# Cross-attention layer: a new placement of the side work, one merged VectorE pair, another first and last iteration

**Profile.** The page is one execution under the profiler, slowest core; times in us unless marked ns, Lnnn a source line. Parts: engine busy times, 40 slices in busy tenths (PEclk is TensorE's granted clock), DMA queues, the critical chain, the costliest instruction groups (busy, mean ns, idle before and its releaser), DMA issues.

```text
span 437.9 us, 9780 instructions
## 1 busy us (share of the span) xinstructions
PE 379.1 (87%) x3804; PEld 207.2 (47%) x3804; DVE 315.1 (72%) x624; ACT 254.9 (58%) x350; POOL 213.0 (49%) x175
## 2 busy tenths in 40 slices
PE   7859679999999989999999999998999987878730
PEld 5425334564446545554455454654455444444310
DVE  2137746566888688886898688868888699886526
ACT  2123236666656776676666765677667664667631
POOL 6452541707452675447571785167545754153260
PEclk9979969999999999999999999999999998999885
DMA  6585462521343053603452144304350220010002
GB/s 195 102 241 137 137 196 73 191 81 53 120 145 125 7 167 132 190 3 115 139 182 60 52 167 150 122 5 171 138 180 4 75 99 30 4 49 4 1 17 79
DMA packets 28877, 45.33 MB, mean 104 GB/s; under 512 B 4256, under 2 KB 11040, under 8 KB 28832
## 3 DMA queue, kind: packets, MB, share of 16 engines
q1 hardware_dynamic: 26512, 39.47, 28.8%
q0 software_dynamic: 1008, 3.67, 2.4%
q10 hardware_dynamic: 1312, 1.58, 1.4%
HBM read 13.76 MB, written 4.19 MB: 41 GB/s over the span
## 4 chain that ended last, share of the span: by engine, by line
PE 61%; ACT 13%; SPq 9%; issue 6%; DVE 5%; DMA 2%; POOL 2%; ACTq 0%; POOLq 0%; DVEq 0%
PE ps_o L880 15%; PE ps_side L788 11%; PE ps_t L849 10%; ACT probs L512 10%; PE ps_s L827 8%; PE ps_side L781 6%; SPq L280 5%; PE ps_s L857 3%; PE ps_side L805 3%; SPq L267 3%; PE ps_t L857 3%; ACT oT L519 2%; DVE block_max L649 2%; DMA stack_K<-parts_k 1%; PE ps_side L797 1%
## 5 line engine op out<-in xcount | busy, mean ns | idle before, releaser
L649 DVE TENSOR_REDUCE block_max<-ps_s 128x8 f32<-128x1024 f32 x160 | 193.8, 1220 | 63.5 <-PE ps_s L857 62.7
L512 ACT ACTIVATE probs<-ps_t 128x1024 f32<-128x1024 f32 x150 | 153.4, 1022 | 77.4 <-PE ps_t L857 76.7
L880 PE MATMUL ps_o<-probs,v_op 128*32 128x512 f32 (+3 forms) x1024 | 90.5, 448 | 4.9 <-ACT probs L512 4.9
L827 PE MATMUL ps_s<-stack_K,stack_Q 53*128 53x384 f32 (+3 forms) x512 | 81.1, 376 | 9.8 <-DMA stack_Q<-parts_q 5.1
L849 PE MATMUL ps_t<-stack_Q,stack_K 55*128 55x384 f32 (+2 forms) x480 | 70.0, 349 | 19.6 <-ACT probs L512 14.2
L827 PEld LDWEIGHTS ps_s<-stack_K,stack_Q 53*128 53x128 f32 x512 | 41.6, 189 | 67.9 <-issue 42.0
L459 POOL TENSOR_TENSOR acc<-acc,base 128x256 f32<-128x256 f32 x32 | 23.3, 728 | 74.9 <-DVE acc L692 73.8
L849 PEld LDWEIGHTS ps_t<-stack_Q,stack_K 55*128 55x128 f32 x480 | 39.6, 189 | 38.1 <-ACT probs L512 31.3
L418 POOL TENSOR_TENSOR parts_k<-proj_k,parts_k 128x512 fp32r<-128x512 f32 x14 | 17.8, 1270 | 61.8 <-ACT parts_k L537 61.8
L857 PE MATMUL ps_s<-triangle,select 64*128 64x128 bf16 (+1 forms) x680 | 46.0, 214 | 0.0
L857 PE MATMUL ps_t<-triangle,select 64*128 64x128 bf16 (+1 forms) x600 | 38.7, 208 | 0.0
(11 more groups left out here) (108 smaller groups left out, 489.8 us busy)
## 6 DMA issues: line engine op xcount, KB each, us to landing
stack_K<-parts_k SPq DMA_DIRECT2D x96, 128.0 KB, 2.8
stack_Q<-parts_q SPq DMA_DIRECT2D x90, 128.0 KB, 2.9
ctxT_sb<-in_ctxT SPq DMA_DIRECT2D x8, 512.0 KB, 3.5
x_sb<-in_x SPq DMA_DIRECT2D x8, 512.0 KB, 4.1
xT_sb<-in_xT SPq DMA_DIRECT2D x7, 512.0 KB, 3.6
out<-y POOLq DMA_DIRECT2D x7, 512.0 KB, 3.4
stack_Q<-parts_q ACTq DMA_DIRECT2D x6, 128.0 KB, 5.4
xT_sb<-in_xT ACTq DMA_DIRECT2D x1, 512.0 KB, 9.5
```

Of the source, the lines that this page charges most:

```text
L512: nc.scalar.activation(probs[:, slot:slot + 2, :], t_banks(b, j)[:], ACT.Exp, scale=SCALE).then_inc(p_ready, 1)
L649: v.tensor_reduce(dst, ps_s[n % 2][:].rearrange("p b (c k) -> p (b c) k", k=P), AX.X, ALU.max)\
L827: mm(banks[:, s, c:c + w], q_s[rows, pair, tile * P:(tile + 1) * P], k_s[rows, pair, 0:w], start=(k == 0), stop=False, skip_group_check=True)
L880: last = mm(ps_o[r * VC:(r + 1) * VC, S - w:S], v_op[b % 2][:, tile, 4 * group + r, :], probs[:, slot, c:c + w], start=(tile == 0), stop=( ...
```

**Old kernel.**

| what | value |
|---|---|
| time, median of 3 runs | 438.29 us (437.45 to 438.78) |
| the profiled execution: time, span | 439.7 us, 437.9 us |
| granted TensorE clock over the span | 0.96 of full |
| TensorE busy | 379.1 us (87%) |
| VectorE busy | 315.1 us (72%) |
| ScalarE busy | 254.9 us (58%) |
| GpSimd busy | 213.0 us (49%) |
| TensorE on the chain that ended last | 61% |

**Task.**

```python
Q = relu(x @ Wq.T + bq); K = relu(ctx @ Wk.T + bk); V = relu(ctx @ Wv.T + bv)
Qh, Kh, Vh = (split_heads(a, 16) for a in (Q, K, V))
scores = einsum('bhqd,bhkd->bhqk', Qh, Kh) / sqrt(16)
scores = where(key_mask == 0, -2**32 + 1, scores)     # keys whose row sums to 0
scores = where(causal == 0, -2**32 + 1, scores)
attn = softmax(scores) * query_mask                   # queries whose row sums to 0
out = einsum('bhqk,bhkd->bhqd', attn, Vh) merged + x
out = gamma * (out - mean) / (std(ddof=1) + 1e-8) + beta
```

**Change tried.** The table `SIDE` gives the side work other steps, `BACK` says by how many iterations an output or a maxima job lies back (the fourth output group now two, so it falls into step 0), and `HIGH`, `NORM`, `MASK_STEP`, `X_STEP` and `Y_STEPS` follow. VectorE's test of the query sums and its multiplication with the reciprocal become one operation. At the beginning the fixed rows are issued by GpSimd in halves and no longer by SyncE, other loads change queue, and VectorE makes the low part of the first queries. In the last iteration VectorE copies the outputs, normalises and scales the last batch but one, and adds the residual of the last group; GpSimd applies gamma and beta of the last batch but one ahead of the last residuals, and the last batch has its own output buffer.

```diff
...
-SIDE = {0: ("VS", 0), 1: ("M", 1), 2: ("K", 0), 4: ("O", 0), 5: ("Q", 0), 7: ("V", 0), 8: ("V", 1), 9: ("V", 2),
-        10: ("O", 1), 11: ("M", 0), 12: ("V", 3), 13: ("O", 2), 14: ("KM", 0), 15: ("K", 1), 17: ("Q", 1), 18: ("O", 3)}
-HIGH = {3: ("K", 0), 6: ("Q", 0), 16: ("K", 1), 18: ("Q", 1)}
-MASK_STEP = 12
-X_STEP = 16
-NORM = {2: 0, 3: 1, 5: 2, 6: 3, 7: 4, 8: 5, 11: 6}
-Y_STEPS = (12, 13, 14, 15)
+SIDE = {0: ("O", 3), 1: ("M", 1), 2: ("K", 0), 4: ("V", 0), 5: ("O", 0), 6: ("VS", 0), 7: ("V", 1), 9: ("V", 2),
+        10: ("O", 1), 11: ("M", 0), 12: ("Q", 0), 14: ("V", 3), 15: ("O", 2), 16: ("KM", 0), 17: ("K", 1), 19: ("Q", 1)}
+BACK = {("O", 0): 1, ("O", 1): 1, ("O", 2): 1, ("O", 3): 2, ("M", 1): 1}
+LAST_STEP = 18
+HIGH = {0: ("Q", 1, 0), 3: ("K", 0, 1), 13: ("Q", 0, 1), 18: ("K", 1, 1)}
+MASK_STEP = 14
+X_STEP = 17
+NORM = {3: 0, 4: 1, 6: 2, 7: 3, 8: 4, 12: 5, 13: 6}
+Y_STEPS = (14, 15, 17, 19)
+NORM_LAST = {2: (0, 1), 3: (2, 3), 4: (4, 5), 5: (6,)}
+Y_LAST = 5
 PV_AFTER = {2: 0, 4: 1, 0: 2}
...
         return t + 1
-    return t - 1 if job[0] == "O" or job[:2] == ("M", 1) else t
+    return t - BACK.get(job, 0)
...
         oT = [sb(f"oT{i}", [P, S], F32) for i in range(2)]
-        x_total = sb("x_total", [P, NT], F32)
-        query_mask = [sb(f"query_mask{i}", [P, NT], F32) for i in range(2)]
+        x_total = [sb(f"x_total{i}", [P, NT], F32) for i in range(2)]
         recip = sb("recip", [P, NT, 4], F32)
...
         stats = sb("stats", [P, NT, 6], F32)
-        mean = sb("mean", [P, NT], F32)
+        two_means = sb("two_means", [P, NT], F32)
         gap = sb("gap", [P, NT], F32)
...
         y = sb("y", [P, NT, D], F32)
+        y_last = sb("y_last", [P, NT, D], F32)
...
         fixed_ready = sem("fixed_ready")
-        fixed_in = [sem(f"fixed_in{i}") for i in range(2)]
+        fixed_in = [[sem(f"fixed_in{i}{hf}") for hf in range(HALVES)] for i in range(2)]
         ctx_in = sem("ctx_in")
...
+            if (t, m) == (B, LAST_STEP):
+                return ("O", GROUPS - 1), B - 1
             job = SIDE.get(m)
...
-        def fix_rows(eng, i):
+        def fix_rows(eng, i, hf):
...
                     first = s * SUB + COARSE
-                    eng.dma_start(stack[o][i][first:first + rows, :, :].bitcast(F32),
-                                  fixed[o][:].unsqueeze(1).to_broadcast([rows, PAIRS, S])).then_inc(fixed_in[i], 16)
-
-        def stack_half(eng, o, b, hf):
+                    eng.dma_start(stack[o][i][first:first + rows, hf * 4:hf * 4 + 4, :].bitcast(F32),
+                                  fixed[o][:].unsqueeze(1).to_broadcast([rows, PAIRS // 2, S])).then_inc(fixed_in[i][hf], 16)
+
+        def stack_half(eng, o, b, hf, chosen=(0, 1)):
             if b >= 2:
...
             for r, part in sorted(enumerate(K_PART if o == "K" else Q_PART), key=lambda row: row[1]):
+                if part not in chosen:
+                    continue
                 if part == 1:
...
                 else:
-                    sp.wait_ge(fixed_in[b], 4 * 16)
+                    sp.wait_ge(fixed_in[b][hf], 4 * 16)
                 for s in range(2):
...
             load_ctx(0)
-            load("V", (wv_sb[:, :, 0:D], wvT.rearrange("(c p) n -> p c n", p=P)),
-                 (bv_sb[:, 0:D], bv.partition_broadcast(P)))
-            sp.wait_ge(fixed_ready, 2)
-            fix_rows(sp, 0)
+            load_xT(0)
             stack_half(sp, "K", 0, 0)
+            stack_half(sp, "Q", 0, 0, (1,))
             stack_mask(0, 0)
...
             load_x(0)
-            fix_rows(sp, 1)
             for t in range(B + 1):
...
                     load("G", (gamma_sb[:], gamma.partition_broadcast(P)), (beta_sb[:], beta.partition_broadcast(P)))
-                if t == 0:
+                if t < B:
                     stack_maxima(t, 0)
...
                     stack_half(sp, "Q", b, 0)
-                if 1 <= t < B:
-                    stack_maxima(t, 0)
-                if b < B:
                     stack_mask(b, 0)
+                    stack_mask(b, 1)
                     if b + 1 < B:
                         load_ctx(b + 1)
-                    stack_mask(b, 1)
                     stack_half(sp, "K", b, 1)
...
                 sp.wait_ge(last_scaled, q + 1)
-                sp.dma_start(out[B - 1, q * P:(q + 1) * P, :], y[:, q, :]).then_inc(last_out, 16)
+                sp.dma_start(out[B - 1, q * P:(q + 1) * P, :], y_last[:, q, :]).then_inc(last_out, 16)
             sp.wait_ge(last_out, NT * 16)
...
                             base=NT - 1, pattern=[[0, S]], channel_multiplier=-1).then_inc(fixed_ready, 1)
+            pool.wait_ge(fixed_ready, 2)
+            fix_rows(pool, 0, 0)
             g.affine_select(out=ident[:], in_=ident[:], compare_op=ALU.not_equal, fill=1.0, base=0,
...
             pool.wait_ge(const_ready, N_CONST_POOL + N_CONST_DVE)
-            steps.done(g.memset(v_op[0][:], 0.0))
+            fix_rows(pool, 0, 1)
...
-            low("Q", 0, 0)
             value_sum(0)
+            steps.done(g.memset(v_op[0][:], 0.0))
+            low("Q", 0, 1)
             values(0)
-            low("Q", 0, 1)
+            for hf in range(HALVES):
+                fix_rows(pool, 1, hf)
             steps.done(g.memset(v_op[1][:], 0.0))
-            for t in range(B + 1):
+            for t in range(B):
                 b = t + 1
+                if t >= 1:
+                    low("Q", t, 1)
+                if t >= 2:
+                    residual(t - 2, 3)
                 if b < B:
...
                     residual(t - 1, 0)
+                    residual(t - 1, 1)
                 if b < B:
                     low("Q", b, 0)
-                if t >= 1:
-                    residual(t - 1, 1)
-                if b < B:
                     value_sum(b)
...
                     leave(t - 2)
-                if b < B:
-                    low("Q", b, 1)
-                if t >= 1:
-                    residual(t - 1, 3)
+            residual(B - 2, 3)
+            addend(B - 1)
+            residual(B - 1, 0)
+            leave(B - 2)
+            residual(B - 1, 1)
+            residual(B - 1, 2)
             pool.wait_ge(out_done, (B - 1) * 16)
...
                     act.wait_ge(norm_ready, b + 1)
-                    if b >= 1:
+                    if 1 <= b < B - 1:
                         act.wait_ge(out_done, b * 16)
-                nc.scalar.activation(y[:, q, :], acc[b % 2][:, q, :], ACT.Identity, bias=shift[:, q:q + 1],
+                nc.scalar.activation((y if b < B - 1 else y_last)[:, q, :], acc[b % 2][:, q, :], ACT.Identity, bias=shift[:, q:q + 1],
                                      scale=rstd[:, q:q + 1]).then_inc(y_ready, 1)
+            act.dma_start(w_sb["Q"][:], wqT.rearrange("(c p) n -> p c n", p=P)).then_inc(w_in["Q"], 16)
             act.dma_start(b_sb["K"][:], bk).then_inc(w_in["K"], 16)
             act.dma_start(b_sb["Q"][:], bq).then_inc(w_in["Q"], 16)
-            act.dma_start(w_sb["Q"][:], wqT.rearrange("(c p) n -> p c n", p=P)).then_inc(w_in["Q"], 16)
-            act.dma_start(xT_sb[:], xT[0].rearrange("(c p) s -> p c s", p=P)).then_inc(xT_in, 16)
+            act.dma_start(wv_sb[:, :, 0:D], wvT.rearrange("(c p) n -> p c n", p=P)).then_inc(w_in["V"], 16)
+            act.dma_start(bv_sb[:, 0:D], bv.partition_broadcast(P)).then_inc(w_in["V"], 16)
...
                 high(o, 0, 0)
-            stack_half(act, "Q", 0, 0)
+            stack_half(act, "Q", 0, 0, (0,))
             act.wait_ge(const_ready, N_CONST_POOL + N_CONST_DVE)
...
                         exponentials(b, j)
-                        if j % GROUP_STEPS == 0 and j > 0:
+                        if j % GROUP_STEPS == 0 and j > 0 and b < B - 1:
                             copy_output(b, j // GROUP_STEPS - 1)
-                    if j == 0 and t >= 1:
+                    if j == 0 and 1 <= t < B:
                         copy_output(t - 1, GROUPS - 1)
+                    if m in Y_STEPS and 2 <= t < B:
+                        scale_rows(t - 2, Y_STEPS.index(m))
+                    if m in HIGH and 1 <= t + HIGH[m][2] < B:
+                        high(HIGH[m][0], t + HIGH[m][2], HIGH[m][1])
                     job, b = side_of(t, m)
...
                         evacuate(job, b)
-                    if m in HIGH and t + 1 < B:
-                        high(HIGH[m][0], t + 1, HIGH[m][1])
-                    if m in Y_STEPS and t >= 2:
-                        scale_rows(t - 2, Y_STEPS.index(m))
             for q in range(NT):
...
                 dve.wait_ge(x_in[b % 2], (b // 2 + 1) * 16)
-                steps.done(v.tensor_reduce(x_total[:], x_sb[b % 2][:], AX.X, ALU.add))
-                v.tensor_scalar(query_mask[b % 2][:], x_total[:], 0.0, None, ALU.not_equal).then_inc(query_ready, 1)
+                v.tensor_reduce(x_total[b % 2][:], x_sb[b % 2][:], AX.X, ALU.add).then_inc(query_ready, 1)
...
                 steps.done(v.reciprocal(recip[:], view[:, :, :, DH]))
```

(49 more changed lines are left out.)

**After the run.** Change in run time: +1.8%.

The changed kernel takes 445.96 us (median of 5 runs, 444.67 to 455.66) against 438.29 us before: ratio 1.0183, 95% interval 1.0155 to 1.0212. The forecast was 425 us.

The account below looks back on a forecast made before the run. TensorE was taken as the engine the others wait for, idle mid-run mostly for ScalarE's exponentials. Savings of 6 + 3 + 3.4 + 1 = 13.4 us take 438.3 to about 425 us, range 417 to 434.

Parts of the forecast that it names:

- The step tables: Mid-run steps: more side work covers ScalarE's exponentials, recovering 5 of TensorE's 8.8 us waits, about 6 us with the seventh iteration.
- The ending: At the end: statistics no longer wait for gamma and beta, 3.4 us; ScalarE loses row scaling and copies, about 1 us.
- The beginning: At the start: moving fixed rows to GpSimd's queue takes about a third off TensorE's 8.7 us of waits, 3 us.
- The merged pair: On VectorE: the two operations merged into one are off the path and count nothing.
- The way to the other side: TensorE waits 2.1 us for VectorE in each of seven iterations, steps gain nothing: about 448.6 us; chance of slower 0.08.

**Why the prediction was wrong.**

**The main cause.** The new placement puts short operations of VectorE beside GpSimd's long ones, and directly ahead of what TensorE waits for. There they last until GpSimd is done (one of 128x32 took 2.24 us instead of 0.19 us and ended 0.05 us after GpSimd's): 8.5 us of such hold-ups an iteration instead of 4.3 to 4.4 us, and between 105 and 375 us TensorE waited 14.8 us for VectorE to scale outputs, where it had not waited for that before. With four of GpSimd's long operations per batch left out (gamma, beta, and the two that build the addend of the residual) that wait is 3.0 us, and the changed kernel takes 418.6 us instead of 446.0, the kernel before 431.6 instead of 438.3. So these operations cost 27.4 us in the new order and 6.7 us in the old. Without them the change makes the kernel 13.0 us faster, close to the 13.4 us that were forecast, but made up differently, so the closeness is luck; with them it is 7.7 us slower. The difference of about 21 us is what the forecast left out. Gamma, beta and the addend were not taken out one by one, so their shares are open.

**The step tables were forecast to give 6 us**, by covering more of ScalarE's exponentials with other TensorE work. The named effect is real: TensorE's waits for exponentials between 105 and 375 us fell from 8.8 to 2.0 us, and iteration 1, in which the change has only 1.3 us of hold-ups, fell from 48.0 to 44.3 us. With the four operations of GpSimd left out an iteration takes 45.1 us in the new order and 47.2 us in the old. The step that failed was to keep VectorE's durations as they were, and with them to put TensorE's waits for VectorE at nothing. With everything running, an iteration takes 47.8 us against 47.2 us at the full clock, and two of the five iterations from 2 to 6 had a further 2.9 and 1.5 us from TensorE's clock, which fell to half after it had waited 2.6 us for a held operation. The five together went from 236.9 to 243.4 us, the shorter iteration 7 from 41.2 to 43.6 us.

**The ending was forecast to give 4.4 us**: 3.4 us because the statistics of the last batch no longer wait for gamma and beta, and 1 us because ScalarE loses the output copies and the row scaling of one batch. The first part came out: the statistics start 0.5 us after the last scaling instead of 3.84 us, and in the new order the stretch from the last block maximum to the end took 49.5 us with the old ending, 45.6 us with the new one and the copies on ScalarE (one profile each). What the sum had no term for is the other side of the move. Layer norm and row scaling now stand ahead of the output copies on VectorE, held by GpSimd's addend on the way, and TensorE waited 5.9 us for one copy (5.5 us with the old tables put back) and was then granted 0.50 of its clock (0.61). With the copies alone back on ScalarE the ratio to the kernel before fell from 1.0183 to 1.0070, about 5 us. The stretch to the end was still 45.6 us then, against 43.1 us before: at its start TensorE still waits 2.6 us for a held output scaling. With the four operations of GpSimd left out it was 43.1 us in the changed kernel, copies on VectorE, and 39.5 us in the kernel before. Moving an operation to another engine was priced by what the first engine gains, and its place in the second one's order was not.

**The beginning was forecast to give 3 us**, by a third off the waits for the first stacked queries and the first maxima. In the profiled execution the first block maximum came 1.2 us earlier and iteration 0 was 2.4 us shorter, 3.6 us together; three more profiles with the new beginning and the new tables give 2.0 to 5.0 us. The size came out, but not by the mechanism: those waits went from 8.7 to 9.7 us, and what disappeared was a wait of 3.1 us for the first transposed input, which had no term. That is luck, and it rests on one profile of the kernel before. With the old tables put back, the new beginning and iteration 0 together took 4.3 us longer than before.

**The merged pair was forecast to be off the path.** That held but for one place: in iteration 7 of the kernel before, the test that the merge removes was held for 2.21 us under beta, a block maximum stood behind it, and TensorE waited 0.56 us for that. With the old tables and the rest of the change this hold-up is gone. The change also leaves out a multiplication of the mean, which had taken 2.0 us for four elements a partition because it was held. There the hold-up stayed: the next operation of the layer norm with two inputs in SBUF (`gap` squared) takes 1.7 us on average where it took 0.15 us. So removing a held operation removes the hold-up only if what follows is not held in its place.

**The way to the other side** that the forecast named, a wait for VectorE of 2.1 us in each of seven iterations, with 448.6 us, is close to what happened: TensorE waited 14.8 us in 11 waits for VectorE's output scaling, and the time was 446.0 us. The number is luck in part, since it let the steps gain nothing and the end keep its 4.4 us. It was given a chance of only 0.08 for want of a mechanism, although the profile before had one: 2012 ns on average for an operation on the mean whose neighbour of the same size took 151 ns. The single wait of 2.1 us from which it was built was itself such a hold-up: that operation was held for 2.25 us by GpSimd's addend, and the block maximum that TensorE waited for stood behind it.

**What to carry to other kernels.**

When work moves in time, look first for short operations with long durations in the profile before, and find what on the other engine ends with them; then place the long operations of that engine against the short ones that something waits for. The cost of a hold-up is decided by what stands behind it, not by its length: in the old order 4.3 us an iteration cost TensorE nothing in iterations 2 to 6, and one such hold-up ahead of a block maximum in iteration 7 cost it 2.1 us; in the new order 8.5 us, in part ahead of a shared bank, undid a gain of 2 us an iteration. A control in which the suspect is left out of both kernels tells "expensive" from "expensive in this order".

**What the runs showed of the hardware.**

- A held VectorE operation is recorded as busy for the whole hold-up, not as idle: 2.24 us for a 128x32 operation that takes 0.19 us, ending 0.05 us after GpSimd's. A higher busy share of VectorE (72% to 75%) was here a sign of waiting.
- Held were only VectorE operations that read and write SBUF, with two inputs there or a `TENSOR_SCALAR` from SBUF to SBUF. In the profile after, 28 reductions from SBUF (`row_min`) began while GpSimd was running and took their ordinary 0.15 to 0.19 us, and five reciprocals of 128x4 took 178 to 179 ns (178 ns at the shortest), ending about 0.95 us before GpSimd's operation. No statistics operation, and no output scaling, which has one input in PSUM, began under a running operation of GpSimd, so the runs do not show those.
- A single wait of TensorE of 2.58 us, inside a stretch of 3.10 us in which it was busy 0.57 us, was followed by 6.8 us at about half the clock (granted 0.50 and 0.55; 0.50 and 0.53 in a second kernel at the same place). The two iterations concerned took 50.7 and 50.8 us instead of 47.8 us. After equal waits of 2.60 and 2.59 us in two later iterations of the same execution the clock stayed at 1.00, so the runs show no rule for it.
